# Node values of a two-layer graph network: selection products of the copied transposed values in place of products with both weight halves

**Trace summary.** One profiled execution on the slowest core, in us unless ns is written; L12 is line 12 of the kernel. 1 busy time (PEld: TensorE's weight loads), 2 busy tenths in 40 slices (PEclk: granted clock), 3 DMA queues, 4 the chain that ended last, 5 costly groups with the idle time before them and its releaser, 6 DMA issues.

```text
span 583.1 us, 6651 instructions
## 1 busy us (share of the span) xinstructions
PE 529.4 (91%) x1988; PEld 355.8 (61%) x1988; DVE 447.3 (77%) x788; ACT 302.9 (52%) x517; POOL 100.7 (17%) x116
## 2 busy tenths in 40 slices
PE   0952996999999999999999999898899999999997
PEld 0310443444444665767777777675688787888885
DVE  2558686889879666957678989788788888888885
ACT  3344304030104427456576777685767666677673
POOL 0000000000000000014556656789000000000000
PEclk9967798999999999999999999899999999999999
DMA  8999999999877877600000000008899999999931
GB/s 346 399 409 409 396 397 417 395 411 375 311 278 257 289 286 250 216 1 2 0 2 1 1 1 2 0 0 274 312 376 380 386 372 385 385 375 383 377 141 32
DMA packets 62541, 146.20 MB, mean 251 GB/s; under 512 B 2689, under 2 KB 9009, under 8 KB 59953
## 3 DMA queue, kind: packets, MB, share of 16 engines
q1 hardware_dynamic: 57376, 142.62, 65.6%
q10 hardware_dynamic: 5136, 3.24, 1.9%
HBM read 143.75 MB, written 2.10 MB: 250 GB/s over the span
## 4 chain that ended last, share of the span: by engine, by line
PE 63%; DMA 11%; POOL 8%; DVE 7%; issue 5%; ACT 3%; SPq 3%; POOLq 0%; DVEq 0%; ACTq 0%
PE ps L1222 18%; PE ps L1153 15%; PE ps L1228 10%; DMA slots<-adj 6%; PE ps L1205 4%; PE ps L1122 4%; POOL accs L509 4%; PE ps L1124 4%; PE ps L1123 4%; DMA slots<-adj_t 3%; DMA strips<-adj_t 2%; POOL accs L511 2%; PE ps L1264 2%; SPq L413 2%; ACT slots L564 1%
## 5 line engine op out<-in xcount | busy, mean ns | idle before, releaser
L1027 DVE TENSOR_TENSOR adj_lo<-units,adj_hi 128x2048 fp32r<-128x2048 f32 x64 | 149.2, 2335 | 31.6 <-ACT adj_hi L680 31.4
L680 ACT ACTIVATE adj_hi<-units 128x2048 fp32r<-128x2048 f32 x64 | 122.7, 1921 | 53.8 <-PE ps L1228 53.8
L1153 PE MATMUL ps<-strips,feat 128*128 128x512 f32 x248 | 120.2, 633 | 23.1 <-ACT feat L558 23.1
L1222 PE MATMUL ps<-adj_hi,mixed_hi 128*128 128x512 f32 x256 | 100.8, 394 | 2.6 <-ACT adj_hi L680 2.6
L1153 PEld LDWEIGHTS ps<-strips,feat 128*128 128x128 f32 x248 | 50.0, 204 | 86.2 <-issue 76.3
L1222 PE MATMUL ps<-adj_hi,mixed_lo 128*128 128x512 f32 x256 | 100.0, 390 | 0.0
L509 POOL TENSOR_TENSOR accs<-accs,prods 128x512 f32<-128x512 f32 x32 | 45.3, 1416 | 301.8 <-DVE accs L1017 301.8
L669 ACT ACTIVATE prods<-ps,node 128x128 f32<-128x128 f32 x256 | 69.6, 384 | 19.5 <-PE ps L1124 18.4
L1228 PE MATMUL ps<-adj_lo,mixed_hi 128*128 128x512 f32 x256 | 71.0, 399 | 1.2 <-DVE adj_lo L1027 1.2
L1122 PE MATMUL ps<-w_hi,h_hi 128*128 128x512 f32 x128 | 54.6, 426 | 3.7 <-DVE accs L1017 3.7
L1222 PEld LDWEIGHTS ps<-adj_hi,mixed_hi 128*128 128x128 f32 x256 | 48.1, 188 | 13.5 <-ACT adj_hi L680 3.4
(11 more groups left out here) (122 smaller groups left out, 622.5 us busy)
## 6 DMA issues: line engine op xcount, KB each, us to landing
units<-adj_t SPq DMA_DIRECT2D x64, 1024.0 KB, 6.4
slots<-adj_t SPq DMA_DIRECT2D x25, 1024.0 KB, 11.8
slots<-adj SPq DMA_DIRECT2D x4, 2048.0 KB, 17.3
strips<-adj_t SPq DMA_DIRECT2D x5, 1280.0 KB, 18.4
strips<-adj_t SPq DMA_DIRECT2D x4, 1536.0 KB, 18.4
strips<-adj_t SPq DMA_DIRECT2D x3, 1792.0 KB, 13.7
strips<-adj_t SPq DMA_DIRECT2D x4, 1024.0 KB, 13.4
strips<-adj_t SPq DMA_DIRECT2D x8, 512.0 KB, 4.4
```

The source lines that it names most:

```text
L680: nc.scalar.activation(adj_hi[u % 2][:, :], unit[u], ACT.Copy).then_inc(s_hi, 1)
L1027: nc.vector.tensor_tensor(adj_lo[u % 2][:, :], unit[u], adj_hi[u % 2][:, :].bitcast(F32), ALU.subtract).then_inc(s_lo, 1)
L1153: ins = nc.tensor.matmul(total[c][:, :], feat[:, k, :], chunk_of(k, c), start=k == 0, stop=False)
L1222: nc.tensor.matmul(out_bank[h][:, :], m, adj_hi[u % 2][:, j * CH:(j + 1) * CH], start=False, stop=False)
```

**Old kernel.**

- time, median of 3 runs: 585.65 us (584.88 to 587.91)
- profiled execution, its time / its span: 584.86 / 583.1 us
- TensorE (PE) busy over the span: 529.4 us, 91%
- VectorE (DVE) busy: 447.3 us, 77%
- ScalarE (ACT) busy: 302.9 us, 52%
- 270 to 330 us: PE, DVE, ACT busy of 60 us: 59.75, 47.36, 40.02 us
- 330 to 400 us: PE, DVE, ACT busy of 70 us: 65.20, 59.80, 52.50 us
- 400 to 420 us: DMA busy share: 0.90 (0.06 from 330 to 400 us)

**Reference program.**

```python
h = relu(layernorm(x))
d = adj.sum(1) ** -0.5
x = x + ((adj * d[:, None] * d[None, :]) @ h) @ W.T      # layer 0
h = relu(layernorm(x))
node = h @ W1                                            # layer 1: 4096 x 16
hw = einsum('nc,kcf->nkf', h, W2)
m = einsum('nk,nkf->nf', node, hw)
out = x + relu(adj @ m + node @ b)
```

**Change tried.** The row form of the node values was made by eight products a group: for each tile, the high and the low part of transposed h2 against both halves of W1 side by side (32 columns), which VectorE then added up. Now only the transposed form is computed from h2. It is copied and split as before, high in partitions 0 to 31 and low in 32 to 63 of `node_three`. Then four products a group, with those 64 partitions as the stationary side and a fixed 64 x 16 selection matrix of ones as the moving side, give the row form, high plus low. On VectorE the low part of the next group now comes ahead of tile 3 and the copy of node behind it, the other way round than before; on TensorE the selection products stand behind tile 3. In the opening, the transposed products come ahead of the first piece of the last chunk.

```diff
-        w1_both = sb("w1_both", [P, 2 * K], F32R)
+        pick = sb("pick", [2 * ROOM, K], F32R)
...
+            dve.wait_ge(s_const, 8)
+            nc.vector.tensor_tensor(pick[:, :], ident[0:2 * ROOM, 0:K], ident[0:2 * ROOM, ROOM:ROOM + K],
+                                    ALU.add).then_inc(s_pick, 1)
...
             def copy_node(g, par):
-                dve.wait_ge(s_nodeps, g + 1)
-                nc.vector.tensor_reduce(
-                    out=node[:, par, :].rearrange("p (t k) -> p t k", t=G),
-                    in_=ps_node[:, 0:G * 2 * K].rearrange("p (t h k) -> p t k h", t=G, h=2),
-                    axis=mybir.AxisListType.X, op=ALU.add).then_inc(s_node, 1)
+                dve.wait_ge(s_picked, g + 1)
+                nc.vector.tensor_copy(node[:, par, :], ps_node[:, 0:G * K]).then_inc(s_node, 1)
...
                 combine(g, par, 2, step, first)
                 if more > 0:
-                    copy_node(g + 1, 1 - par)
+                    node_low(g + 1)
...
                 combine(g, par, 3, step, first)
                 if more > 0:
-                    node_low(g + 1)
+                    copy_node(g + 1, 1 - par)
...
+            node_low(0)
             copy_node(0, 0)
-            node_low(0)
             group(0, 0, v, first=True)
...
-            def nodes(g, par, more=True):
+            def nodes(g, par):
+
+                pe.wait_ge(s_h2t_lo, g + 1)
+                h = (h2_hi[par][:, :], h2_lo[par][:, :])
+                three(ps_node_t[:, :], (w1_hi[:, :], w1_lo[:, :]), h).then_inc(s_nodeps, 1)
+
+            def pick_nodes(g, more=True):
+
                 if more:
                     pe.wait_ge(s_x1, g + 2)
-                pe.wait_ge(s_h2t_lo, g + 1)
-                h = (h2_hi[par][:, :], h2_lo[par][:, :])
+                pe.wait_ge(s_node_lo, g + 1)
                 for t in range(G):
-                    dst = ps_node[:, t * 2 * K:(t + 1) * 2 * K]
-                    nc.tensor.matmul(dst, tile(h[0], t), w1_both[:, :], start=True, stop=False)
-                    nc.tensor.matmul(dst, tile(h[1], t), w1_both[:, :], start=False, stop=True)
-                three(ps_node_t[:, :], (w1_hi[:, :], w1_lo[:, :]), h).then_inc(s_nodeps, 1)
+                    ins = nc.tensor.matmul(ps_node[:, t * K:(t + 1) * K],
+                                           node_three[0:2 * ROOM, bass.ds(g * CH + t * P, P)], pick[:, :],
+                                           start=True, stop=True)
+                ins.then_inc(s_picked, 1)
...
                 mix_products(g, par, 3)
+                if more > 0:
+                    pick_nodes(g + 1, more > 1)
                 last_chunk(*LAST_AT.get((g, 3), (0, 0)))
...
+            nodes(0, 0)
             last_chunk(0, FIRST)
-            nodes(0, 0)
+            pe.wait_ge(s_pick, 1)
+            pick_nodes(0)
```

More of the change, by code:

```diff
@@ L246, in two_graph_layers @@
         s_h2t = sem("h2t_copied")
-        s_nodeps = sem("node_in_psum")
+        s_nodeps = sem("node_t_in_psum")
+        s_picked = sem("node_in_psum")
+        s_pick = sem("pick_set")
         s_node = sem("node_copied")
@@ L573, in _ @@
             act.wait_ge(s_w, 80)
-            for dst in [w1_hi[:, r:r + K] for r in STACK] + [w1_both[:, 0:K]]:
+            for dst in [w1_hi[:, r:r + K] for r in STACK]:
                 nc.scalar.activation(dst, w1_raw[:, :], ACT.Copy).then_inc(s_w1, 1)
@@ L908, in split_w2 @@
                                             ALU.subtract).then_inc(s_w2_lo, 1)
-            dve.wait_ge(s_w1, len(STACK) + 1)
-            for dst in [w1_lo[:, r:r + K] for r in STACK] + [w1_both[:, K:2 * K]]:
+            dve.wait_ge(s_const, 8)
+            nc.vector.tensor_tensor(pick[:, :], ident[0:2 * ROOM, 0:K], ident[0:2 * ROOM, ROOM:ROOM + K],
+                                    ALU.add).then_inc(s_pick, 1)
+            dve.wait_ge(s_w1, len(STACK))
+            for dst in [w1_lo[:, r:r + K] for r in STACK]:
                 nc.vector.tensor_tensor(dst, w1_raw[:, :], w1_hi[:, 0:K].bitcast(F32),
@@ L1244, in group @@
                 if more > 0:
-                    nodes(g + 1, 1 - par, more > 1)
+                    nodes(g + 1, 1 - par)
                 else:
@@ L1273, in _ @@
                     transposes(0, first=True)
-            pe.wait_ge(s_w1_lo, len(STACK) + 1)
+            pe.wait_ge(s_w1_lo, len(STACK))
+            nodes(0, 0)
             last_chunk(0, FIRST)
-            nodes(0, 0)
+            pe.wait_ge(s_pick, 1)
+            pick_nodes(0)
             group(0, 0, first=True)
```

**Outcome.** The kernel needs nearly the same time, 0.31% more.

The changed kernel takes 587.06 us (median of 20 runs, 585.53 to 589.31) against 584.96 us of the kernel before (20 runs, 583.63 to 587.98). The ratio is 1.0031, with a 95% interval of 1.0017 to 1.0045: 1.0 to 2.6 us slower. (Ratios in this document are those on record for the runs compared, and can differ a little from the quotient of two medians.) The profiled execution took 587.14 us, its span 585.4 us.

What follows compares the result with a forecast made beforehand. TensorE and VectorE limits lie close together in the eight node groups, with VectorE setting the late ones. About 2 us gained early and 3 us lost at the last three boundaries sum to +1 us: 586.6 us, range 582.5 to 590.0.

Steps and rivals of the forecast that it cites:

- The mechanism that I named: Group boundaries: node copy queued behind tile 3's sums makes ScalarE start late and VectorE wait, roughly 1.1 us per boundary.
- The size of the bubble: VectorE's chain at each group boundary: a new wait of roughly 1.1 us, sums resuming near 332.9 instead of 332.14 us.
- The saving on TensorE: Each node group: eight products costing 0.9 us give way to four selection products at about 0.45 us, net 0.45 us.
- the opening and the early groups: Opening nodes and groups 0 to 2: longer TensorE work hides the bubble and keeps 0.45 us each; about 2 us gained.
- The loss: Last three group boundaries, where VectorE sets the pace: about 1 us lost at each, 3 us.
- The sum of +2 and -3 us: Whole kernel: about 2 us gained in opening and early groups, 3 us lost at the last three boundaries; +1 us time.
- I had priced it at up to 0.5 us: Low part alone ahead of tile 3: no bubble, VectorE's sums slightly delayed in late groups, 0 to +0.5 us.

**Why the prediction was right, and where its terms were not.**

The change was forecast to cost about 1 us (586.6 us, within 0.5% of before); it measured 587.06 us, 0.31% slower.

**The main cause is the late copy of node, and it is shown.** The selection products need the low part of the transposed values and stood behind tile 3 on TensorE, and the copy of their result stood behind tile 3's sums in VectorE's queue, so the row form of node came late. ScalarE's first products of each group need it, and VectorE's next sums need those products. ScalarE's waits for node went from none to 19.8 us, VectorE's for ScalarE's products from 3.3 to 11.2 us; VectorE waited 4.8 us less for TensorE, so 3.1 us more in all. With the copy brought ahead of tile 3's sums, and the selection products before the last bank of tile 3, the same kernel took 584.23 us against 587.28 us. With the kernel before and only the copy moved behind tile 3's sums, it took 587.41 us against 584.70 us. From the first transposes to the first opening of a chunk, the late copy costs 3.0 us in the one pair (144.90 against 141.89 us) and 2.8 us in the other (146.68 against 143.88 us). In the first pair the selection products moved as well, since the copy needs them; the second pair holds none. The mechanism that I named is the one that the runs bear out.

**The size of the bubble was about right.** At the end of group 3 I forecast that VectorE would resume its sums some 1.1 us later: 0.7 us for the copy and ScalarE's first bank, and 0.4 us for the low part ahead. Counted from the transposes made in that group (319.72 us before, 320.97 us after) it resumed at 12.46 us before and at 13.48 us after: 1.0 us later.

**The saving on TensorE was mis-sized by a factor of three.** I priced four selection products at the pace of the eight, 0.11 us each, and reached 0.45 us net a group. The eight cost 0.89 us, as reckoned, but the four cost 0.74 us: the first starts 0.32 us after the last large product where the next large one would start after 0.22 us, the four take 0.53 us up to the last-chunk product, and the large product behind that comes 0.11 us later than it did. The net is 0.15 us a group, so the stage up to the transposes of group 3 gave 0.23 us, where I had forecast about 2 us for the opening and the early groups. The Trainium skill ("TensorE: Matmul & The Clock Gate", section "Back-to-back issue gap") gives about 81 ns a product for a stream of weight loads and matmuls of 128 columns; the trace has 0.11 us for 32 columns, so here the measurement decides.

**The loss was sized right, but only a part of it shows against the kernel before.** I forecast 3 us from the last three boundaries, about 1 us each. From the transposes of group 3 to the first opening the stage grew by 1.25 us over five. Against the changed kernel with the copy early the loss is 3.0 us, as forecast. Most of the difference lies in one stretch, from group 6 to group 7:

| us | before | changed | changed, copy early |
|---|---|---|---|
| first transposes to those of group 3 | 57.91 | 57.68 | 57.72 |
| group 3 to group 6 | 52.04 | 52.83 | 52.09 |
| group 6 to group 7 | 18.12 | 18.20 | 16.38 |
| group 7 to the first opening | 15.81 | 16.19 | 15.70 |
| sum | 143.88 | 144.90 | 141.89 |

There the kernel before already lost time in another way. TensorE waited 2.35 us for a bank, its granted clock then fell to 1.2 GHz for 3.4 us, and VectorE waited for its products. From the transposes of group 6 to the first opening, VectorE's sums waited 5.5 us for TensorE and none for ScalarE before, and 1.3 us for TensorE and 4.8 us for ScalarE in the changed kernel, of which this is the row:

```profile
DVE accs L1020 <- ACT prods L672: 4.8, 4, 1.4
```

So one wait took the place of the other. From group 6 to group 7 the late copy costs 1.8 us against the changed kernel with the copy early (16.38 us), and 0.1 us against the kernel before.

The sum of +2 and -3 us therefore came out right partly by luck. About 2.0 us were indeed gained and 3.0 us lost (143.88 to 141.89 to 144.90 us), but 1.74 us of the gain came from this one late stretch, where the prediction had none, and 0.2 us from the early groups, where it had all of it. Which part of the change removes the old loss in that stretch, the new products, their place or the early low part, was not separated.

**What the early low part does to the small operations.** It costs VectorE 0.68 us ahead of tile 3, but behind the transposed products it can fill a time in which GpSimd adds. In the kernel before, the small layer norm operations started together with GpSimd's addition, and one of them lasted until that addition was over.

The kernel before, end of group 3:

```profile
326.12 1.29 POOL L509 TENSOR_TENSOR accs<-accs,prods 128x512 f32<-128x512 f32 x1 [2.84 <-DVE accs L1017]
326.15 0.17 DVE L794 RECIPROCAL tmp<-tmp 128x4 f32<-128x4 f32 x1
326.35 1.08 DVE L795 TENSOR_TENSOR tmp<-tmp 128x4 f32<-128x4 f32 x1
...
328.72 0.15 DVE L804 SCALAR_TENSOR_TENSOR ln<-tmp 128x4 f32<-128x4 f32 x1
```

The changed kernel:

```profile
328.32 0.18 DVE L797 RECIPROCAL tmp<-tmp 128x4 f32<-128x4 f32 x1
328.53 0.43 DVE L798 TENSOR_TENSOR tmp<-tmp 128x4 f32<-128x4 f32 x1
...
330.24 0.15 DVE L807 SCALAR_TENSOR_TENSOR ln<-tmp 128x4 f32<-128x4 f32 x1
```

That chain took 2.72 us and takes 2.07 us, which at this boundary pays for the low part's 0.68 us: from the end of tile 2's sums to the start of tile 3's it was 3.23 us and is 3.22 us. The transposed products now come first, and VectorE's low part rarely has to wait for ScalarE's copy of them: 1.4 us in all, against 4.3 us with the same order on VectorE and the products as before.

**The early low part is harmless only together with the rest.** In the kernel before, the low part alone moved ahead of tile 3 cost 3.1 us (588.17 against 585.08 us), and 1.9 us of the middle stage, where the change costs 0.9 us. I had priced it at up to 0.5 us. In group 3 the small operations behind it took 2.99 us there and 2.07 us in the changed kernel, so a part of its price depends on when it meets GpSimd.

**What stays open.** The medians differ by 1.0 to 2.6 us, the middle stage by 0.9 to 1.0 us, and the last stage not at all. What is left, up to some 1.7 us, would lie in the first stage, where the start of the first transposes spreads from 243.2 to 245.7 us in six traces of kernels whose first stage is that of before, and is 245.1 to 245.3 us in three with the change. Whether the change shifts that stage at all was not settled.

**What to carry to other kernels.**

When an operand is derived from a later result to save work on the busiest engine, look first at who waits for it: here 0.15 us a group was saved on TensorE, and a copy behind the sums in VectorE's queue cost the stage 3 us in all. Placing the small producing products inside the block before, and the copy ahead of that block's sums, turned the same change from 0.3% slower into 0.3% faster. Compare stretch by stretch before crediting a gain or a loss to the reason that was forecast: nearly all of that 0.3% came from one stretch in which the kernel before was held up in another way. Price tiny matmuls by the gap between the large ones around them, not by their own pace.

**What the runs showed of the hardware.**

- A VectorE operation on four columns that takes 0.16 to 0.17 us alone took 1.08 us (326.35 to 327.43 us) while GpSimd's addition ran from 326.12 to 327.41 us, and with the low part alone moved ahead a copy of four columns took 1.22 us (to 332.47 us) beside a GpSimd operation that ended at 332.44 us: it is held until GpSimd is through, not slowed in proportion. VectorE's low part, which reads PSUM, took 0.68 us in the same places. The Trainium skill ("SBUF — State Buffer", section "Who interferes with whom") describes this as an exclusive lock, held for the whole instruction, on a port pair that the two engines share, taken by VectorE for copies in a two-port mode and for two inputs from SBUF; the trace agrees with its numbers above.
- TensorE's granted clock fell after a wait of VectorE's making. In the kernel before it waited 2.35 us for a bank, ran on at full clock for 1.3 us, and then matmuls that had started 0.23 us apart started 0.43 us apart, at 1.2 instead of 2.4 GHz, for about 3.4 us:

```profile
366.84 0.50 PE L1122 MATMUL ps<-w_hi,h_hi 128*128 128x512 f32 x1 [2.35 <-DVE accs L1017]
...
369.35 0.63 PE L1124 MATMUL ps<-w_hi,h_lo 128*128 128x512 f32 x1
369.78 0.63 PE L1122 MATMUL ps<-w_hi,h_hi 128*128 128x512 f32 x1
```

- Such a wait does not always bring the clock down. It fell in seven of nine traces, after waits of 1.74 to 2.37 us; in the second trace of the changed kernel, after waits of 1.74 and 1.61 us, and with the low part alone moved, after 2.34 us, it did not.
- A low clock costs nothing where another engine sets the pace. The second trace of the changed kernel had no low clock in group 5, and the stretch from the transposes of group 6 to those of group 7 took 18.23 us there against 18.20 us in the trace with it: VectorE's chain set both. Where VectorE has to wait for TensorE it can cost: with the low part alone moved ahead, where the clock stayed high, the stretch took 16.17 us against 18.12 us before. The two kernels differ in more than the clock there, so its share of that difference is not shown.
